# First feed-forward's loop in pairs of tiles, its rows turned by plain matmuls with the identity as the moving operand

## The chip, the core and the metric

The kernel runs on one core of a Trainium2 chip. Its engines work side by side, each on its own queue: TensorE (PE for matmuls, PEld for the loads of their stationary operand), VectorE (DVE), ScalarE (ACT), GpSimd (POOL) and SyncE (SP, which here only issues transfers). They wait for one another through semaphores. The metric is the device time of one execution in microseconds (us); lower is better.

## The reference

A two-layer Perceiver block in float32 on 64 x 32 = 2048 rows of 256 values: per layer a cross-attention, a self-attention and a routed feed-forward, each behind a layer norm and added to x. The change is in the first layer's feed-forward, which sends each row to one of 32 experts:

```python
logits = x_flat @ router_w.T + router_b
routed_idx = jnp.argmax(logits, axis=-1)
def expert_mlp(w1, b1, w2, b2):            # w1: 256 x 64, w2: 64 x 256
    h = jax.nn.relu(x_flat @ w1 + b1)
    return jax.nn.relu(h @ w2 + b2)
y_all = jax.vmap(expert_mlp)(weights1, bias1, weights2, bias2)
out_flat = y_all[routed_idx, jnp.arange(n)]
```

## The kernel before

The stages run one after the other: the small attentions of layer 0 (to about 275 us of the span), the first feed-forward (to 492 us), the cross-attention of layer 1, its self-attention, and the second feed-forward from about 1500 us to the end.

`routed_ffn0` has two blocks. The first (lines 771 to 934) normalises the rows, finds each row's expert, sorts the rows by expert into slots, and scatters them with their row numbers into `x_slots` in HBM. An expert's slots are padded to whole tiles of 128, so there are `TILES0` = 47 tiles whatever the routing.

The second block (lines 961 to 1064) is the loop over these tiles, written out in full. For each tile t:

- SP (lines 964 to 973) reads the tile's expert number into a register, starts the transfer of its weights (`WB`, 192.5 KB) and then that of the tile's rows (`XS`, 128.5 KB). There are `NB` = 8 buffers of each. From t = 8 on it first waits until `out(t - 8)` is done (s_y).
- PE (lines 1006 to 1012) goes `turn(t)`, `hidden(t-1)`, `out(t-2)`. `turn` is two transposes of 128 x 128 into PSUM (line 987). `hidden` is two matmuls over k with 64 stationary columns (line 996). `out` is one matmul with 65 rows and 256 moving columns (line 1003), the 65th row being the bias.
- DVE copies the turned rows to SBUF (line 1019) and works out, in two instructions, where each row goes (lines 1024 and 1031). ACT applies the two ReLUs (lines 1049 and 1056).
- POOL scatters the 128 rows of the result to `y_rows` in HBM (line 1063). When all have landed, SP reads them back in four parts (line 978) and DVE adds them to x (line 1041).

All data are float32, and a plain float32 matmul is two PE instructions, each with its own load of the stationary operand. A transpose is one. The trace counts these instructions, the listing of the program counts matmuls. The order on each engine is the order in which the code is written: no scheduler changes it.

Of the kernel before, what the change touches and what calls it, by code (L numbers as in the profile page):

```python
# [24 lines left out]
P = 128  # L25
# [683 lines left out]
TILES0 = (TOK + NE0 * (P - 1)) // P  # L709
# [3 lines left out]
def routed_ffn0(nc, tag, X, g, dram):  # L713
# [5 lines left out]
    with ExitStack() as ctx:  # L719
# [8 lines left out]
        HT = [sb(f"hidden_t{i}", [H0 + 1, P]) for i in range(2)]  # L728
# [3 lines left out]
        with ExitStack() as ctx2:  # L732
# [38 lines left out]
            with nc.Block() as block:  # L771
# [48 lines left out]
                def _(dve):  # L820
# [35 lines left out]
                    for i in range(2):  # L856
                        nc.vector.memset(HT[i][H0:H0 + 1, :], 1.0)
# [78 lines left out]
        with ExitStack() as ctx3:  # L936
            a3 = Scope(nc, ctx3, tag + "e")
            NB = 8
            XS = [a3.sb(f"xs{i}", [P, XE]) for i in range(NB)]
            WB = [a3.sb(f"w_expert{i}", [P, FW]) for i in range(NB)]  # L940
            XT = [a3.sb(f"xt{i}", [P, KT, P]) for i in range(2)]
            Y = [a3.sb(f"y{i}", [P, D]) for i in range(NB)]
            ID = [a3.sb(f"row{i}", [P, 1], U32) for i in range(NB)]
            PR = [a3.sb(f"pad_row{i}", [P, 1]) for i in range(2)]
            YR = a3.sb("y_rows", [P, TILES, D])
            s_xs = [a3.sem(f"slots_loaded{i}") for i in range(NB)]
            s_wb = [a3.sem(f"expert_loaded{i}") for i in range(NB)]
            s_ys = [a3.sem(f"y_scattered{i}") for i in range(NB)]
# [3 lines left out]
            pX = [a3.ps(f"pX{i}", [P, KT, P]) for i in range(2)]  # L952
            pH = [a3.ps(f"pH{i}", [H0, P]) for i in range(2)]
            pY = [a3.ps(f"pY{i}", [P, D]) for i in range(2)]
            N = TILES0

            def uses(t):

                return 16 * (t // NB + 1)

            with nc.Block() as block:
                @block.sync
                def _(sp):
                    for t in range(N):
                        i = t % NB
                        if t >= NB:
                            sp.wait_ge(s_y, t - NB + 1)
                        e = sp.value_load(E32[0:1, t:t + 1], min_val=0, max_val=NE0 - 1)
                        sp.dma_start(WB[i][:, :], dram["ffn0_w"][bass.ds(e, 1)].rearrange("a p n -> p (a n)")
                                     ).then_inc(s_wb[i], 16)  # L970
                        if t >= NB:
                            sp.wait_ge(s_id, t - NB + 1)
                        sp.dma_start(XS[i][:, :], xs[t * P:(t + 1) * P, :]).then_inc(s_xs[i], 16)
                    for i in range(NB):
                        sp.wait_ge(s_ys[i], 16 * len(range(i, N, NB)))
                    y = ys[1:1 + TOK, :].rearrange("(t p) d -> p t d", p=P)
                    for c in range(PASSES):
                        sp.dma_start(YR[:, c * TPC:(c + 1) * TPC, :], y[:, c * TPC:(c + 1) * TPC, :]
                                     ).then_inc(s_yr[c], 16)

                @block.tensor
                def _(pe):
                    def turn(t):
                        pe.wait_ge(s_xs[t % NB], uses(t))
                        wait(pe, s_te, t - 1)
# [5 lines left out]
                    def hidden(t):  # L991
                        pe.wait_ge(s_wb[t % NB], uses(t))
                        pe.wait_ge(s_te, t + 1)
                        wait(pe, s_hr, t - 1)
                        for k in range(KT):
                            mm = nc.tensor.matmul(pH[t % 2][:, :], WB[t % NB][:, k * H0:(k + 1) * H0],
                                                  XT[t % 2][:, k, :], start=(k == 0), stop=(k == KT - 1))
                        mm.then_inc(s_h, 1)

                    def out(t):  # L1000
                        pe.wait_ge(s_hr, t + 1)
                        wait(pe, s_ye, t - 1)
                        nc.tensor.matmul(pY[t % 2][:, :], HT[t % 2][:, :], WB[t % NB][0:H0 + 1, KT * H0:KT * H0 + D],
                                         start=True, stop=True).then_inc(s_y, 1)

                    for t in range(N + 2):
                        if t < N:
                            turn(t)
                        if 0 <= t - 1 < N:
                            hidden(t - 1)  # L1010
                        if t >= 2:
                            out(t - 2)

                @block.vector
                def _(dve):
                    def rows_across(t):
                        dve.wait_ge(s_t, t + 1)
                        wait(dve, s_h, t - 1)
                        nc.vector.tensor_copy(XT[t % 2][:, :, :], pX[t % 2][:, :, :]).then_inc(s_te, 1)

                    def pad_row(t):
                        row = XS[t % NB][:, D:XE]
                        wait(dve, s_id, t - 1)
                        nc.vector.tensor_scalar(PR[t % 2][:, :], row, 0.0, PAD[:, t:t + 1], ALU.is_equal, ALU.mult
                                                ).then_inc(s_pr, 1)

                    def row_known(t):
                        dve.wait_ge(s_pr, t + 1)
                        if t >= NB:
                            dve.wait_ge(s_ys[t % NB], uses(t - NB))  # L1030
                        nc.vector.tensor_tensor(ID[t % NB][:, :], PR[t % 2][:, :], XS[t % NB][:, D:XE], ALU.add
                                                ).then_inc(s_id, 1)

                    for t in range(N):
                        rows_across(t)
                        pad_row(t)
                        row_known(t)
# [6 lines left out]
                def _(act):  # L1044
                    for t in range(N + 1):
                        if t < N:
                            act.wait_ge(s_h, t + 1)
                            wait(act, s_y, t - 1)
                            nc.scalar.activation(HT[t % 2][0:H0, :], pH[t % 2][:, :], ACT.Relu,
                                                 bias=WB[t % NB][0:H0, FW - 1:FW]).then_inc(s_hr, 1)  # L1050
                        if t > 0:
                            u = t - 1
                            act.wait_ge(s_y, u + 1)
                            if u >= NB:
                                act.wait_ge(s_ys[u % NB], uses(u - NB))
                            nc.scalar.activation(Y[u % NB][:, :], pY[u % 2][:, :], ACT.Relu).then_inc(s_ye, 1)

                @block.gpsimd
                def _(pool):
                    for t in range(N):  # L1060
                        pool.wait_ge(s_ye, t + 1)
                        pool.wait_ge(s_id, t + 1)
# [1071 lines left out]
```

## Time and profile before

| what | before |
|---|---|
| median of 3 runs | 1969.39 us (1963.25 to 1969.78) |
| the profiled execution | 1963.34 us, span 1961.6 us |
| loop of the first feed-forward, first turned tile to last `out` | 354.1 to 478.9 us of the span |
| one tile in the steady loop | 2.62 us (PE from 404.79 to 407.42) |
| PE in the loop, 359 to 476 us | busy 117.00 of 117.00 us, granted clock 0.50 |
| DMA share in the loop | 0.56, 171 GB/s |

How to read it: busy time says that an engine has an instruction under way. The granted clock is the share of TensorE's full speed (2.4 GHz) that the chip gives; 0.50 is 1.2 GHz. "PEld" may overlap "PE", since the next stationary operand loads while a matmul streams.

### The profile page before, as it was taken

Reading aid. Unit: us, or ns where it says so; the run is one execution under the profiler, and the core shown is the slowest. Engines: PE = TensorE matmul, PEld = TensorE weight load, DVE = VectorE, ACT = ScalarE, POOL = GpSimd, SP = SyncE. Lnnn points to the kernel's source line nnn. Section 1 sums busy time; section 2 is a strip of 40 time slices with the busy share of each in tenths; the row PEclk is TensorE's granted clock in tenths of the full one; section 3 lists DMA queues with packets and bytes.
Section 4 is the critical chain, followed back from the end, with each engine's and each line's share of the span. In section 5 each row is a group of like instructions: output and inputs, shape, how many; then the busy total and the mean of one; then the engine's idle time right before and its main releaser. Section 6 shows DMA issues by size and latency. Waiting matters only on the chain. (4 is left out here: it accounts for less than half of the span.)

```text
span 1961.6 us, 39082 instructions
## 1 busy us (share of the span) xinstructions
PE 1629.3 (83%) x13714; PEld 1195.6 (61%) x13715; DVE 940.4 (48%) x2638; ACT 713.1 (36%) x1607; POOL 608.0 (31%) x584
## 2 busy tenths in 40 slices
PE   6788743797489999999999999776507999999997
PEld 4555533464387878788787878454404555566554
DVE  3577644222376757667575766267311222222222
ACT  4243311222365656566665656332101111111111
POOL 3355422233142515243342513244260111111111
PEclk9798865555699999999999999887558999999999
DMA  4000032554420313121121311100893111111111
GB/s 134 14 3 3 3 89 75 176 173 147 131 81 28 95 32 88 38 69 54 54 72 35 89 32 55 28 3 2 264 401 109 24 22 22 22 22 24 22 22 14
DMA packets 120211, 135.72 MB, mean 69 GB/s; under 512 B 18500, under 2 KB 113476, under 8 KB 118052
## 3 DMA queue, kind: packets, MB, share of 16 engines
q1 hardware_dynamic: 108884, 115.50, 19.5%
q0 software_dynamic: 10176, 17.65, 3.9%
q8 instruction: 75, 1.23, 0.3%
q10 hardware_dynamic: 1040, 1.05, 0.2%
q14 instruction: 36, 0.29, 0.0%
HBM read 102.92 MB, written 31.24 MB: 68 GB/s over the span
## 5 line engine op out<-in xcount | busy, mean ns | idle before, releaser
L1194 PE MATMUL L1x_pS<-L1x_ctx_t_parts,L1x_queries_to_context 128*128 128x258 f32 x1536 | 209.9, 287 | 1.0 <-DVE L1x_queries_to_context L1372 1.0
L1194 PE MATMUL L1x_pM<-L1x_qt_parts,L1x_ctx_parts 128*128 128x512 f32 x768 | 196.9, 405 | 11.6 <-DVE L1x_qt_parts L1421 10.0
L1544 POOL TENSOR_TENSOR L1x_ctx_t_parts<-L1x_ctx_t,L1x_ctx_t_parts 128x514 fp32r<-128x514 f32 x64 | 83.3, 1301 | 395.1 <-ACT L1x_ctx_t_parts L1497 395.0
L1194 PEld LDWEIGHTS L1x_pS<-L1x_ctx_t_parts,L1x_queries_to_context 128*128 128x128 f32 x1536 | 196.7, 191 | 5.7 <-issue 1.2
L1976 POOL DMA_INDIRECT out<-L1fe_y,L1fe_rows x39 | 60.7, 1558 | 423.3 <-DVE L1fe_y L2024 412.5
L1194 PEld LDWEIGHTS L1x_pM<-L1x_qt_parts,L1x_ctx_parts 128*128 128x128 f32 x768 | 140.7, 189 | 51.9 <-DVE L1x_qt_parts L1421 15.4
L1958 ACT ACTIVATE all_x<-L1fe_pG 128x512 f32<-128x512 f32 x78 | 46.6, 597 | 333.3 <-PE L1fe_pG L1906 333.3
L1511 ACT ACTIVATE L1x_probs<-L1x_pS,L1x_neg_max 128x257 f32<-128x257 f32 x256 | 121.5, 475 | 105.3 <-DVE L1x_neg_max L1414 101.4
L1929 PE MATMUL L1fe_pY<-L1f_w_experts,all_x 128*128 x624 | 144.9, 385 | 9.3 <-ACT all_x L1966 9.2
L1906 PE MATMUL L1fe_pG<-L1f_w_experts,all_x 128*128 x312 | 148.6, 599 | 1.2 <-DVE all_x L1986 1.2
L1906 PE MATMUL L1fe_pU<-L1f_w_experts,all_x 128*128 x312 | 147.4, 595 | 0.0
L1929 PEld LDWEIGHTS L1fe_pY<-L1f_w_experts,all_x 128*128 128x128 f32 x624 | 115.3, 190 | 32.5 <-issue 18.4
L2017 DVE COPY all_x<-L1fe_pH 128x512 f32<-128x512 f32 x39 | 27.0, 692 | 225.0 <-PE L1fe_pH L1916 225.0
L1421 DVE TENSOR_TENSOR L1x_qt_parts<-L1x_pA,L1x_qt_parts 128x512 fp32r<-128x512 f32 x128 | 87.2, 686 | 72.7 <-ACT L1x_qt_parts L1469 72.7
L1414 DVE TENSOR_REDUCE L1x_neg_max<-L1x_pS 128x1 f32<-128x257 f32 x256 | 106.1, 418 | 20.9 <-PE L1x_pS L1194 20.8
L1906 PEld LDWEIGHTS L1fe_pU<-L1f_w_experts,all_x 128*128 128x128 f32 x312 | 56.7, 191 | 78.6 <-issue 78.5
L651 POOL TENSOR_TENSOR L_s<-L_s,L_mx 128x512 f32<-128x512 f32 x48 | 53.1, 1123 | 159.6 <-DVE L_mx L524 159.1
L1431 DVE TENSOR_SCALAR L1x_probs<-L1x_probs,L1x_recips 128x257 f32<-128x257 f32 x256 | 95.5, 416 | 4.6
L1906 PEld LDWEIGHTS L1fe_pG<-L1f_w_experts,all_x 128*128 128x128 f32 x312 | 59.6, 192 | 60.3 <-issue 58.4
L1535 POOL TENSOR_TENSOR L1x_ctx_parts<-L1x_ctx,L1x_ctx_parts 128x512 fp32r<-128x512 f32 x64 | 82.0, 1281 | 46.0 <-ACT L1x_ctx_parts L1503 46.0
L1372 DVE SCALAR_TENSOR_TENSOR L1x_queries_to_context<-L1x_pS,L1x_queries_to_context 128x256 fp32r<-128x256 f32 x160 | 57.1, 417 | 64.6 <-ACT L1x_queries_to_context L1458 63.7
L1258 PE MATMUL L1x_pA<-all_ident,L1x_probs 128*128 128x128 f32 x512 | 70.3, 275 | 18.5 <-DVE L1x_probs L1431 18.5
(242 smaller groups left out, 3040.7 us busy)
## 6 DMA issues: line engine op xcount, KB each, us to landing
L1x_ctx_t<-in_ctxT SPq DMA_DIRECT2D x64, 257.0 KB, 2.7
L1x_ctx<-in_ctx SPq DMA_DIRECT2D x64, 256.0 KB, 2.7
L1f_w_experts<-in_ffn_gu SPq DMA_DIRECT2D x8, 2048.0 KB
L0fe_w_expert<-in_ffn_w SPq DMA_DIRECT2D x47, 192.5 KB, 2.4
L1x_ctx_last_rows<-in_ctx_last SPq DMA_DIRECT2D x64, 128.0 KB, 3.1
L1f_w_experts<-in_ffn_d SPq DMA_DIRECT2D x8, 1024.0 KB
x_slots<-L0fr_zeros SPq DMA_DIRECT2D x1, 6039.5 KB, 24.7
L0fe_xs<-x_slots SPq DMA_DIRECT2D x47, 128.5 KB, 2.5
```

The costliest lines, as they stand in the source:

```text
L1194: mm = nc.tensor.matmul(out, lhs(x), rhs(y), start=(first and n == 0), stop=(last and n == len(PARTS) - 1))
L1258: mm = nc.tensor.transpose(pA[k][:, t * P:(t + 1) * P], PRv[:, i, t, k * P:(k + 1) * P], g["ident"][:, :])
L1372: ins = nc.vector.scalar_tensor_tensor(out=Gr[:, 1, m, :, h * L:(h + 1) * L], in0=src, scalar=XD ** -0.5, in1=Gr[:, 0, m, :, h * L:(h + 1) ...
L1414: nc.vector.tensor_reduce(NM[:, i, t:t + 1], pS[t][:, 0:SK], AX.X, ALU.max, negate=True).then_inc(s_nm, 1)
L1421: nc.vector.tensor_tensor(PTr[:, 1, k, :], pA[k][:, :], PTr[:, 0, k, :].bitcast(F32), ALU.subtract).then_inc(s_plo, 1)
L1431: nc.vector.tensor_scalar(PRv[:, i, t, :], PRv[:, i, t, :], RC[:, i, t:t + 1], None, ALU.mult).then_inc(s_p, 1)
L1511: nc.scalar.activation(PRv[:, i, t, :], pS[t][:, 0:SK], ACT.Exp, bias=NM[:, i, t:t + 1], accum_out=SM[:, i, t:t + 1]).then_inc(s_e, 1)
L1535: nc.gpsimd.tensor_tensor(CXr[:, i, 1], CX[:, i, :, :], CXr[:, i, 0].bitcast(F32), ALU.subtract).then_inc(s_cxl, 1)
L1544: nc.gpsimd.tensor_tensor(CTr[:, i, 1, :, 0:SK], CT[:, :, :], CTr[:, i, 0, :, 0:SK].bitcast(F32), ALU.subtract).then_inc(s_ctl, 1)
L1906: mm = nc.tensor.matmul(bank[n][:, :], XST[:, i, k, :], W[:, bass.ds(e * WE + (k * 2 * F1 + off + n * 512), 512)], start=(k == 0), stop=(k ...
L1929: mm = nc.tensor.matmul(pY[:, :], HT[:, f, :], W[:, bass.ds(e * WE + (GU + f * D), D)], start=(f == 0), stop=(f == FT1 - 1))
L1976: pool.indirect_dma_start(out, bass.IndirectOffsetOnAxis(ap=ID[:, t:t + 1], axis=0), Y[:, t % 2, :], None, bounds_check=P + TOK - 1, oob_i ...
```

## The change

The loop now steps over 24 pairs of tiles. `TILES0` is rounded up to an even number, 48.

- PE: `turn(u)` turns the four 128 x 128 blocks of a pair with `nc.tensor.matmul`, the rows as the stationary operand and the identity as the moving one. `hidden(u)` is four matmuls and `out(u)` two. The wait for each tile's weights now stands inside `hidden`'s loop over the two tiles.
- SP: two register loads and two transfers of weights (192.5 KB each), then one transfer of the pair's rows (257 KB). There are `PB` = 4 pair buffers, and from u = 4 on SP waits until `out(u - 4)` is done.
- DVE: one copy of 512 columns, and two instructions on two columns each for the row numbers. ACT: two first ReLUs (each has its own bias) and one second ReLU of 512 columns. POOL: two scatters as before, behind one wait.

```diff
-TILES0 = (TOK + NE0 * (P - 1)) // P
+TILES0 = -(-(TOK + NE0 * (P - 1)) // (2 * P)) * 2
...
-                    for t in range(N):
-                        i = t % NB
-                        if t >= NB:
-                            sp.wait_ge(s_y, t - NB + 1)
-                        e = sp.value_load(E32[0:1, t:t + 1], min_val=0, max_val=NE0 - 1)
-                        sp.dma_start(WB[i][:, :], dram["ffn0_w"][bass.ds(e, 1)].rearrange("a p n -> p (a n)")
-                                     ).then_inc(s_wb[i], 16)
-                        if t >= NB:
-                            sp.wait_ge(s_id, t - NB + 1)
-                        sp.dma_start(XS[i][:, :], xs[t * P:(t + 1) * P, :]).then_inc(s_xs[i], 16)
...
+                    for u in range(N):
+                        if u >= PB:
+                            sp.wait_ge(s_y, u - PB + 1)
+                        for t in (2 * u, 2 * u + 1):
+                            e = sp.value_load(E32[0:1, t:t + 1], min_val=0, max_val=NE0 - 1)
+                            sp.dma_start(WB[t % NB][:, :], dram["ffn0_w"][bass.ds(e, 1)].rearrange("a p n -> p (a n)")
+                                         ).then_inc(s_wb[t % NB], 16)
+                        if u >= PB:
+                            sp.wait_ge(s_id, u - PB + 1)
+                        sp.dma_start(XS[u % PB][:, :, :], xs[2 * u * P:(2 * u + 2) * P, :].rearrange("(j p) d -> p j d", p=P)
+                                     ).then_inc(s_xs[u % PB], 16)
...
-                        for k in range(KT):
-                            mm = nc.tensor.transpose(pX[t % 2][:, k, :], XS[t % NB][:, k * P:(k + 1) * P],
-                                                     g["ident"][:, :])
...
+                        for j in range(2):
+                            for k in range(KT):
+                                mm = nc.tensor.matmul(pX[u % 2][:, j, k, :], XS[u % PB][:, j, k * P:(k + 1) * P],
+                                                      g["ident"][:, :], start=True, stop=True)
...
+                    def hidden(u):
+                        pe.wait_ge(s_te, u + 1)
+                        wait(pe, s_hr, u - 1)
+                        for j in range(2):
+                            w = WB[(2 * u + j) % NB]
+                            pe.wait_ge(s_wb[(2 * u + j) % NB], 16 * uses(u))
+                            for k in range(KT):
+                                mm = nc.tensor.matmul(pH[u % 2][:, j, :], w[:, k * H0:(k + 1) * H0],
+                                                      XT[u % 2][:, j, k, :], start=(k == 0), stop=(k == KT - 1))
...
+                    def out(u):
+                        pe.wait_ge(s_hr, u + 1)
+                        wait(pe, s_ye, u - 1)
+                        for j in range(2):
+                            mm = nc.tensor.matmul(pY[u % 2][:, j, :], HT[u % 2][:, j, :],
+                                                  WB[(2 * u + j) % NB][0:H0 + 1, KT * H0:KT * H0 + D],
+                                                  start=True, stop=True)
...
+                            for j in range(2):
+                                ins = nc.scalar.activation(HT[u % 2][0:H0, j, :], pH[u % 2][:, j, :], ACT.Relu,
+                                                           bias=WB[(2 * u + j) % NB][0:H0, FW - 1:FW])
...
+                            nc.scalar.activation(Y[v % PB][:, :, :], pY[v % 2][:, :, :], ACT.Relu).then_inc(s_ye, 1)
...
+                    for t in range(TILES0):
+                        u, j = t // 2, t % 2
+                        if j == 0:
+                            pool.wait_ge(s_ye, u + 1)
+                            pool.wait_ge(s_id, u + 1)
+                        pool.indirect_dma_start(ys, bass.IndirectOffsetOnAxis(ap=ID[u % PB][:, j:j + 1], axis=0),
+                                                Y[u % PB][:, j, :], None).then_inc(s_ys[u % PB], 16)
```

PE's queue near the start of the loop, before the change. L987 is `turn`, L996 `hidden`, L1003 `out`; the sizes are the result's, and x2 counts matmuls:

```order
L996 MATMUL L0fe_pH<-L0fe_xt,L0fe_w_expert 64x128 x2
L987 MATMUL L0fe_pX<-all_ident,L0fe_xs 128x128 x2
L996 MATMUL L0fe_pH<-L0fe_xt,L0fe_w_expert 64x128 x2
L1003 MATMUL L0fe_pY<-L0fe_w_expert,L0f_hidden_t 128x256
L987 MATMUL L0fe_pX<-all_ident,L0fe_xs 128x128 x2
```

The same place after the change, where L990 is `turn`, L1001 `hidden` and L1009 `out`:

```order
L1001 MATMUL L0fe_pH<-L0fe_xt,L0fe_w_expert 64x128 x4
L990 MATMUL L0fe_pX<-all_ident,L0fe_xs 128x128 x4
L1001 MATMUL L0fe_pH<-L0fe_xt,L0fe_w_expert 64x128 x4
L1009 MATMUL L0fe_pY<-L0fe_w_expert,L0f_hidden_t 128x256 x2
L990 MATMUL L0fe_pX<-all_ident,L0fe_xs 128x128 x4
```

The order of the three steps is kept, each step covers two tiles, and the four in `turn` are now plain matmuls.

SP's queue in the steady loop before: register load, weights, rows of one tile, and the next tile's.

```order
L968 TENSOR_LOAD L0f_tile_expert
L968 ISA x2
L969 ISA
L969 DMA L0fe_w_expert<-in_ffn_w 128x385
L973 DMA L0fe_xs<-x_slots 128x257
```

And after, for one pair (L969 is now the register load, L970 the weights, L974 the rows):

```order
L969 TENSOR_LOAD L0f_tile_expert
L969 ISA x2
L970 ISA
L970 DMA L0fe_w_expert<-in_ffn_w 128x385
L969 TENSOR_LOAD L0f_tile_expert
L969 ISA x2
L970 ISA
L970 DMA L0fe_w_expert<-in_ffn_w 128x385
L974 DMA L0fe_xs<-x_slots 128x2x257
```

The transfer of the rows stands behind two register loads and two transfers of weights, where it stood behind one of each.

## Rows read from the trace of the kernel before

**Rows 1.** The page: PE's busy share and granted clock in 40 slices of 49 us.

```profile
PE   6788743797489999999999999776507999999997
...
PEclk9798865555699999999999999887558999999999
```

**Rows 2.** Busy time by stretch: engines (instructions), clock, DMA share, GB/s.

```profile
60.00:68.00 8.00, 7.38 (x31) 5.37 (x18) 4.51 (x8) 1.26 (x2) 3.06 (x3) 0.52 0.00 0
68.00:80.00 12.00, 12.00 (x128) 7.50 (x129) 11.17 (x30) 7.89 (x14) 8.18 (x10) 1.00 0.04 13
...
359.00:476.00 117.00, 117.00 (x357) 74.48 (x356) 31.01 (x132) 33.30 (x90) 42.04 (x44) 0.50 0.56 171
```

**Rows 3.** Waits, 359 to 476 us: who for whom, us, times, longest.

```profile
PEld L0fe_pH L996 <- issue: 15.2, 45, 0.7
PEld L0fe_pY L1003 <- issue: 14.9, 45, 0.3
```

**Rows 4.** Timeline of one tile: start, length, engine, line.

```profile
404.79 0.63 PE L987 MATMUL L0fe_pX<-all_ident,L0fe_xs 128*128 128x128 f32 x2
...
405.04 0.38 ACT L1056 ACTIVATE L0fe_y<-L0fe_pY 128x256 f32<-128x256 f32 x1 [0.79 <-PE L0fe_pY L1003]
...
405.36 1.12 PE L996 MATMUL L0fe_pH<-L0fe_xt,L0fe_w_expert 128*64 128x128 f32 x4
405.46 0.42 DVE L1019 COPY L0fe_xt<-L0fe_pX 128x256 f32<-128x256 f32 x1 [1.89 <-PE L0fe_pX L987]
405.69 0.96 POOL L1063 DMA_INDIRECT y_rows<-L0fe_y,L0fe_row  x1 [1.67 <-ACT L0fe_y L1056]
405.72 0.34 SPq L969 DMA_DIRECT2D L0fe_w_expert<-in_ffn_w  x1
...
406.40 1.22 PE L1003 MATMUL L0fe_pY<-L0fe_w_expert,L0f_hidden_t 65*128 65x256 f32 x2
...
407.42 0.42 PE L987 MATMUL L0fe_pX<-all_ident,L0fe_xs 128*128 128x128 f32 x1
```

**Rows 5.** Timeline of PE in the router, 300 to 320 us.

```profile
310.74 0.64 PE L806 MATMUL L0fr_pC<-L0fr_onehot,L0fr_ones 128*128 128x128 f32 x2
311.17 3.46 PE L797 MATMUL L0fr_pL<-L0fr_router_w,L0fr_xt 128*128 128x32 f32 x16
```

**Rows 6.** Timeline of PE around a rise of the clock, 65 to 76 us.

```profile
64.66 3.37 PE L367 MATMUL L_psR<-L_L0x_wo,L_o_t 128*128 128x256 f32 x8
67.86 3.60 PE L354 MATMUL L_psR<-L_xt,L_L0x_wq 128*128 128x512 f32 x8
71.30 3.60 PE L354 MATMUL L_psR<-L_ct,L_L0x_wk 128*128 128x512 f32 x8
74.73 1.46 PE L367 MATMUL L_psS<-L_L0x_wv,L_ct 128*128 128x256 f32 x6
```

**Rows 7.** Timeline of SP and PE where the loop begins.

```profile
351.83 0.43 SPq L973 DMA_DIRECT2D L0fe_xs<-x_slots  x1
353.04 0.35 SPq L969 DMA_DIRECT2D L0fe_w_expert<-in_ffn_w  x1
...
354.14 0.69 PE L987 MATMUL L0fe_pX<-all_ident,L0fe_xs 128*128 128x128 f32 x2 [35.70 <-DMA L0fe_xs<-x_slots]
```

**Rows 8.** The page's DMA issues: count, KB each, median us to landing.

```profile
L1x_ctx_t<-in_ctxT SPq DMA_DIRECT2D x64, 257.0 KB, 2.7
...
L0fe_w_expert<-in_ffn_w SPq DMA_DIRECT2D x47, 192.5 KB, 2.4
```

**Rows 9.** The transfer of the tile's rows by itself: landing, min/median/max.

```profile
DMA to landing us min/median/max: 2.3/2.5/4.7
```

**Rows 10.** Timeline of the loop's end.

```profile
476.81 2.08 PE L1003 MATMUL L0fe_pY<-L0fe_w_expert,L0f_hidden_t 65*128 65x256 f32 x4
...
479.99 0.96 POOL L1063 DMA_INDIRECT y_rows<-L0fe_y,L0fe_row  x1 [0.30 <-issue]
```

**Rows 11.** The page's costliest groups: one activation of 512 columns on ACT.

```profile
L1958 ACT ACTIVATE all_x<-L1fe_pG 128x512 f32<-128x512 f32 x78 | 46.6, 597 | 333.3 <-PE L1fe_pG L1906 333.3
```

More of the change, by code:

```diff
@@ L951, in routed_ffn0, with uses @@
             s_yr, s_x = [a3.sem(f"y_loaded{c}") for c in range(PASSES)], a3.sem("x_updated")
[L952 to L959, printed above, removed]
+            pX = [a3.ps(f"pX{i}", [P, 2, KT, P]) for i in range(2)]
+            pH = [a3.ps(f"pH{i}", [H0, 2, P]) for i in range(2)]
+            pY = [a3.ps(f"pY{i}", [P, 2, D]) for i in range(2)]
+            N = TILES0 // 2
+            def uses(u):
+                return u // PB + 1
             with nc.Block() as block:
@@ L1000, in out, with turn @@
[L1000 to L1012, printed above, removed]
+                    def turn(u):
+                        pe.wait_ge(s_xs[u % PB], 16 * uses(u))
+                        wait(pe, s_te, u - 1)
+                        for j in range(2):
+                            for k in range(KT):
+                                mm = nc.tensor.matmul(pX[u % 2][:, j, k, :], XS[u % PB][:, j, k * P:(k + 1) * P],
+                                                      g["ident"][:, :], start=True, stop=True)
+                        mm.then_inc(s_t, 1)
@@ new lines, in out @@
+                    def out(u):
[5 more added lines that the diff above has]
+                                                  start=True, stop=True)
+                        mm.then_inc(s_y, 1)
+                    for u in range(N + 2):
+                        if u < N:
+                            turn(u)
+                        if 0 <= u - 1 < N:
+                            hidden(u - 1)
+                        if u >= 2:
+                            out(u - 2)
@@ L1014, in _ @@
                 @block.vector
                 def _(dve):
[L1016 to L1031, printed above, removed]
+                    def rows_across(u):
+                        dve.wait_ge(s_t, u + 1)
+                        wait(dve, s_h, u - 1)
+                        nc.vector.tensor_copy(XT[u % 2][:, :, :, :], pX[u % 2][:, :, :, :]).then_inc(s_te, 1)
@@ new lines, in pad_rows, with rows_known @@
+                    def pad_rows(u):
+                        wait(dve, s_id, u - 1)
+                        nc.vector.scalar_tensor_tensor(out=PR[u % 2][:, :], in0=XS[u % PB][:, :, D], scalar=0.0,
+                                                       in1=PAD[:, 2 * u:2 * u + 2], op0=ALU.is_equal, op1=ALU.mult
+                                                       ).then_inc(s_pr, 1)
+                    def rows_known(u):
+                        dve.wait_ge(s_pr, u + 1)
+                        if u >= PB:
+                            dve.wait_ge(s_ys[u % PB], 32 * uses(u - PB))
+                        nc.vector.tensor_tensor(ID[u % PB][:, :], PR[u % 2][:, :], XS[u % PB][:, :, D], ALU.add
@@ L1032, in row_known @@
                                                 ).then_inc(s_id, 1)
[L1034 to L1037, printed above, removed]
+                    for u in range(N):
+                        rows_across(u)
+                        pad_rows(u)
+                        rows_known(u)
                     for c in range(PASSES):
```

60 lines of the change are left out of this document (22 added, 38 removed).

## The prediction

> **What bounds the kernel now.** I read the clock and busy slices first, then the stretches, then the waits of the loop, then one period of its timeline, and last its beginning and end. Four slices, from 294 to 490 us, show a 5 for the clock, while most of the kernel has a 9 [rows 1]. Inside the loop of the first feed-forward PE is busy 117.00 of 117.00 us at a granted clock of 0.50, which is 1.2 GHz, and the DMA share is 0.56 [rows 2]. So the loop is bound by PE at its lower clock, and nothing else is near its limit: POOL has 42 of 117 us, ACT 33, DVE 31.
>
> One tile takes 2.62 us, from 404.79 to 407.42: `turn` 0.57, `hidden` 1.04, `out` 1.02 [rows 4]. A float32 matmul with 128 moving columns is two instructions of 0.21 us: in the router such a one takes 310.74 to 311.17, 0.43 us, with a full 128 x 128 stationary operand and at the same clock [rows 5]. By this, streaming takes 2 x 0.21 in `turn` (a transpose is one instruction), 4 x 0.21 in `hidden`, 2 x 0.43 in `out`: 2.13 us. The other 0.49 us are starts: the first weight load of `hidden` and of `out` stands idle about 0.33 us each time before it begins, 45 times each [rows 3], and part of that is not covered.
>
> **The change, part by part, at the clock of 0.50.** For a pair, `turn` becomes 4 plain matmuls, 8 x 0.213 = 1.70 us where four transposes stream 0.85. `hidden` has 8 x 0.213 = 1.70, `out` 4 x 0.427 = 1.71. That is 5.11 us of streaming, and 0.49 us of starts once per pair, not twice: 5.60 us. The wait for the second tile's weights inside `hidden` isn't in the old trace. It costs nothing if its load runs ahead, and at most what the first one costs, 1.04 - 0.85 = 0.19 us. I take 5.7 and keep 5.6 and 5.8. Two tiles cost 5.24 us now. With the rounding to 48 tiles the loop is 24 x 5.7 = 136.8 us against 47 x 2.62 = 123.1: **13.7 us more** (11.3 to 16.1). So the plain matmuls add 24 x 0.85 = 20.4 us, the pairing gives 24 x 0.49 = 11.8 back less up to 4.6 for the new wait, and the 48th tile costs about 2.6.
>
> The rows show this price: 0.21 us for a transpose of 128 columns, 0.43 for the plain matmul. The Trainium skill says the same as a rule (Perfetto Trace Analysis, Transposes): a logical transpose should be done as a transpose and not as a standard matmul. By that rule alone the change loses; it is the first rival below.
>
> **The clock.** What could pay is the clock. Between 64.66 and 67.86 us eight matmul instructions of 256 columns take 0.40 us each, from 71.30 to 74.73 eight of 512 columns take 0.43: twice the rate, and the clock goes from 0.52 in the one stretch to 1.00 in the next [rows 2, 6]. Before that rise PE ran full 128 x 128 float32 matmuls without a break. The loop is as busy, but `hidden` uses 64 of the array's 128 columns and `out` 65 of its 128 rows; only the transposes, 0.57 of 2.62 us, use all of it, and the clock stays at 0.50 [rows 2, 4]. After the change 1.70 of 5.7 us are full-array work, in one piece. Whether that lifts the clock no row of the old trace decides, since it has no such mix. I think it does more often than not.
>
> A loop that is 78% plain matmuls by the timeline stays at 0.50 [rows 2, 4]. The Trainium skill (TensorE: Matmul & The Clock Gate, PE-mode transpose) says that transposes do not bring the clock up because they don't count as PE-busy in the same way. By it the new loop, all plain, would run at 1.00; the trace doesn't contradict this, but neither do the transposes explain the low clock alone.
>
> **What is next late at the higher clock.** At 1.00 PE needs 2.56 us of streaming and up to 0.49 of starts, say 3.0 us a pair. Then the transfers decide. SP may begin with pair u when `out(u-4)` is done, and that is PE's iteration u-2. `turn(u)` opens iteration u, so there is one iteration between, where the tile loop had five. Before, SP's transfer of weights starts 405.72 - 405.04 = 0.68 us after `out` is done (ACT's start marks it) [rows 4]. It takes 0.34; the next one starts 0.78 us after the previous issue ends (351.83 + 0.43 to 353.04) [rows 7]; after that come 0.35 and about 0.04 to the rows' transfer. So this starts 0.68 + 0.34 + 0.78 + 0.35 + 0.04 = 2.19 us after `out(u-4)`. A transfer of 257 KB lands in 2.7 us [rows 8], so 4.9 us in all. The old transfers of rows landed in 2.3 to 4.7 us [rows 9], and three now leave together, so up to 2.19 + 4.7 = 6.9. I take 5.2. PE's work of 3.0 us and this delay of 5.2 fill two iterations, so a pair takes (3.0 + 5.2) / 2 = **4.1 us** (3.95 with 4.9, 4.95 with 6.9). At 0.50 the same is (5.7 + 5.2) / 2 = 5.45, below 5.7: there the transfers stay hidden. POOL's two scatters (1.9 us and one idle 0.30 [rows 4, 10]), DVE (a copy of twice the columns, at most 2 x 0.42 [rows 4], and two short instructions) and ACT (33.30 us for some 45 tiles [rows 2] is 1.5 a pair, and its 512 columns take 0.60 [rows 11]) all fit in 4.1.
>
> With PE now waiting for transfers in every pair the clock may fall again at times. I take 20 pairs at 4.1 and 4 at 5.7: 82.0 + 22.8 = 104.8 us, against 123.1: **18.3 less**.
>
> **Beginning and end, for every case.** The first rows' transfer stands behind one more register load and transfer of weights: it was issued at 351.83, now at 351.83 + 1.21 + 0.39 = 353.4, and lands 0.2 later still: 1.8 to 2 us [rows 7, 8]. At the end the last scatter now starts 1.10 us after the last `out` (476.81 + 2.08 to 479.99). After the change come a ReLU of 0.60, some 0.3 to POOL's start, one scatter of 0.96 and 0.30 between: 2.2, so 1.1 more [rows 10, 11]. Together **3.1 us more**. The zeroed slots and DVE's tables grow from 47 tiles to 48; the zeros are written before the scatters and beside the router's work, so I take nothing.
>
> **The sum.** The forecast is -18.3 + 3.1 = -15.2 us. The profiled execution took 1963.3 us (span 1961.6 and 1.7 around it), which is the low end of the three runs, 1963.25 to 1969.78; the median is 1969.4. I take the middle between execution and median, 1966.4, and get **1951 us**. By the execution alone it is 1948, by the median 1954. Its own range is 1943 (all 24 pairs at 4.0: -27 + 3, from 1966.4) to 1957.
>
> **Rivals.**
> - The clock stays at 0.50. Then nothing pays for the plain matmuls: +13.7 + 3.1 = +16.8, **1983 us** (14 to 19 more). This is slower, and it is decided by one thing, the clock in the loop: as long as it reads 0.50 throughout, each pair takes 5.6 to 5.8 us. For it: the loop was 100% busy and never rose. Against it: the full-array work in a row is now three times as long.
> - The clock comes and goes. Each rise makes PE outrun the transfers, it waits, and the clock falls. With 8 pairs at 4.1 and 16 at 5.7 the loop is 124.0, +0.9, and with the ends +4: **1970 us**. For it: the delay of 4.9 to 6.9 us is longer than PE's 3.0. Against it: the stretch at 68 to 80 us keeps 1.00, but there PE is busy all the time [rows 2].
> - The clock rises and the transfers take the bound at their worst, 4.95 us a pair: 24 x 4.95 = 118.8, -4.3 + 3.1 = -1: 1965 us, so the same as before. I count it with the second.
>
> **Chances.** 0.45 for the forecast, 0.31 for the clock at 0.50, 0.24 for the two between. What a measurement of this kernel can tell from no change is about 0.5%, 10 us. The forecast gives nearly all of "faster" (0.45), the second rival and its like "same" (0.24), the first "slower" (0.31). The cases have both signs, so the range goes from the forecast's low end to the first rival: 1942 to 1984.
>
> **What would show it.** Right: a clock well above 0.50 in the loop, `turn` streaming 0.85 us at it, PE waiting for the rows' transfer before `turn`, pairs near 4.1 us, and the loop about 107 us from first to last. Wrong: 0.50 throughout with pairs of 5.7 us and no wait for DMA; or a wait that I have priced at nothing, such as DVE's for the scatters of four pairs before, which would then stand ahead of `rows_across`. If a plain matmul in `turn` takes other than 0.21 us per instruction at 0.50, the first sum is wrong.

## The result and the profile after

| | before | after |
|---|---|---|
| median of 6 runs each | 1967.73 us (1962.01 to 1971.87) | 1984.38 us (1978.98 to 1987.62) |
| ratio, 95% interval | | 1.0083 [1.0060, 1.0105] |
| the profiled execution | 1963.34 us, span 1961.6 | 1983.56 us, span 1981.5 |
| loop, first `turn` to last `out` | 124.7 us, clock 0.50 | 129.4 us, mean clock 0.75 |
| results read back (SP, line 978, after 980) | from 482.5 us | from 489.3 us |
| cross-attention, first matmul to last | 735.5 us | 743.4 us |

The change makes the kernel slower by 16.65 us, where 15 us less were forecast. Two places show in the profile: the loop and its ends (+6.8 us) and, unforeseen, the cross-attention behind it, whose code is the same (+7.9 us).

**The clock.** From the page after, PE's busy share and granted clock in 40 slices of 49.5 us, to be laid beside [rows 1]:

```profile
PE   6778843676389999999999999786606999999997
...
PEclk9798855776699999999999999887557999999999
```

The three slices from 347 to 495 us now read 7, 7, 6 for the clock and 6, 7, 6 for PE; before, they read 5, 5, 5 and 7, 9, 7. So the clock did rise, and PE, which was never idle inside the loop before, now is. The same by stretches of 20 us, with the columns of [rows 2]:

```profile
360.00:380.00 20.00, 16.72 (x85) 14.02 (x84) 4.47 (x15) 4.25 (x11) 5.75 (x6) 0.76 0.49 144
380.00:400.00 20.00, 15.59 (x80) 12.51 (x80) 3.68 (x12) 4.85 (x12) 7.67 (x8) 0.83 0.64 185
400.00:420.00 20.00, 14.72 (x75) 11.55 (x74) 2.90 (x10) 4.85 (x12) 7.67 (x8) 0.84 0.71 200
420.00:440.00 20.00, 17.53 (x81) 14.33 (x81) 3.58 (x13) 4.85 (x12) 5.82 (x7) 0.73 0.53 153
440.00:460.00 20.00, 16.01 (x72) 12.72 (x71) 3.64 (x12) 4.32 (x12) 7.60 (x8) 0.74 0.58 166
460.00:480.00 20.00, 15.43 (x68) 12.56 (x68) 2.76 (x9) 4.16 (x10) 6.61 (x7) 0.71 0.41 124
```

Each row begins with the length, 20 us, and then PE's busy time. No stretch is at 1.00 or at 0.50, and in none is PE busy all the time. The records of the clock show eight rises and eight falls in the loop, and the loop spends half of its time at either level. Each fall stands in one of PE's waits or at most 1.4 us behind its end, and these waits are of 1.4 to 3.3 us. DMA has more to give than in any of these rows, as an experiment shows below.

**The wait.** The waits of the loop, 355 to 484 us: who for whom, us in total, times, longest. They answer to [rows 3]:

```profile
PE L0fe_pX L990 <- DMA L0fe_xs<-x_slots: 62.7, 15, 37.5
PEld L0fe_pX L990 <- DMA L0fe_xs<-x_slots: 31.4, 16, 3.7
ACT L0fe_y L1066 <- PE L0fe_pY L1009: 17.2, 24, 1.4
POOL y_rows L1075 <- issue: 6.7, 22, 0.3
PEld L0fe_pY L1009 <- issue: 5.4, 23, 0.3
PEld L0fe_pH L1001 <- issue: 3.1, 12, 0.7
```

Of PE's 62.7 us, 37.5 are the wait ahead of the first tile. The other 25.2 stand before 14 of the 23 later pairs, about 1.8 us each, and all of them are for the transfer of rows. Nobody waits for weights. The small starts of `hidden` and `out` ("issue") have shrunk from 15.2 and 14.9 us to 3.1 and 5.4, and they are fewer, as pairing should do.

**Two pairs.** The timeline from 419.7 to 434.2 us (start, length, engine, line), in answer to [rows 4]:

```profile
419.75 1.97 PE L1001 MATMUL L0fe_pH<-L0fe_xt,L0fe_w_expert 128*64 128x128 f32 x8
...
421.65 2.08 PE L1009 MATMUL L0fe_pY<-L0fe_w_expert,L0f_hidden_t 65*128 65x256 f32 x4
...
423.52 1.92 PE L990 MATMUL L0fe_pX<-all_ident,L0fe_xs 128*128 128x128 f32 x8
...
425.37 1.97 PE L1001 MATMUL L0fe_pH<-L0fe_xt,L0fe_w_expert 128*64 128x128 f32 x8
...
427.26 1.22 PE L1009 MATMUL L0fe_pY<-L0fe_w_expert,L0f_hidden_t 65*128 65x256 f32 x4
...
428.52 0.60 ACT L1066 ACTIVATE L0fe_y<-L0fe_pY 128x512 f32<-128x512 f32 x1 [0.53 <-PE L0fe_pY L1009]
429.21 1.44 SPq L970 DMA_DIRECT2D L0fe_w_expert<-in_ffn_w  x2
...
429.50 1.16 PE L990 MATMUL L0fe_pX<-all_ident,L0fe_xs 128*128 128x128 f32 x8 [1.01 <-DMA L0fe_xs<-x_slots]
430.58 1.09 PE L1001 MATMUL L0fe_pH<-L0fe_xt,L0fe_w_expert 128*64 128x128 f32 x8
...
430.70 0.46 SPq L974 DMA_DIRECT2D L0fe_xs<-x_slots  x1
...
431.60 1.13 PE L1009 MATMUL L0fe_pY<-L0fe_w_expert,L0f_hidden_t 65*128 65x256 f32 x4
...
434.19 2.00 PE L990 MATMUL L0fe_pX<-all_ident,L0fe_xs 128*128 128x128 f32 x8 [1.45 <-DMA L0fe_xs<-x_slots]
```

From 419.75 to 425.37 PE runs `hidden`, `out` and `turn` at the low clock without a wait: 5.62 us, in which `turn` has 1.85 us (423.52 to 425.37) for its eight instructions. During the `out` at 427.26 the clock rises, and from 429.50 PE streams all three parts in 3.2 us. After that PE stands idle for 1.45 us, until the rows land that SP asked for at 430.70, and it goes on at the low clock again (2.00 us for the same eight instructions). SP's request left 430.70 - 428.52 = 2.18 us after `out(u-4)` was done; the forecast had 2.19. From 428.52 to the next `turn` are 5.67 us, where the forecast took 5.2. The landing of the rows' transfer by itself over the whole loop, in answer to [rows 9]:

```profile
DMA to landing us min/median/max: 2.8/3.5/5.9
```

**The end of the loop**, in answer to [rows 10]: `out` ends at 480.08 + 3.78 = 483.86, the last scatter starts at 486.86.

```profile
480.08 3.78 PE L1009 MATMUL L0fe_pY<-L0fe_w_expert,L0f_hidden_t 65*128 65x256 f32 x8
...
483.90 0.60 ACT L1066 ACTIVATE L0fe_y<-L0fe_pY 128x512 f32<-128x512 f32 x1 [1.11 <-PE L0fe_pY L1009]
484.33 0.96 POOL L1075 DMA_INDIRECT y_rows<-L0fe_y,L0fe_row  x1 [0.30 <-issue]
485.59 0.96 POOL L1075 DMA_INDIRECT y_rows<-L0fe_y,L0fe_row  x1 [0.30 <-issue]
486.86 0.96 POOL L1075 DMA_INDIRECT y_rows<-L0fe_y,L0fe_row  x1 [0.30 <-issue]
489.34 2.03 SPq L980 DMA_DIRECT2D L0fe_y_rows<-y_rows  x4
```

### The profile page after: what moved, and what is told of

Read it like the earlier page. It is cut to its first block and busy times, and to the rows that moved or that the text cites. A ratio compares the mean times of both kernels' runs of the same rounds, so it can differ in the third digit from the quotient of the medians.

```text
span 1981.5 us, 39005 instructions
## 1 busy us (share of the span) xinstructions
PE 1611.5 (81%) x13818; PEld 1200.9 (61%) x13819; DVE 929.4 (47%) x2569; ACT 706.7 (36%) x1585; POOL 609.1 (31%) x585
## 5 line engine op out<-in xcount | busy, mean ns | idle before, releaser
L1206 PEld LDWEIGHTS L1x_pM<-L1x_qt_parts,L1x_ctx_parts 128*128 128x128 f32 x768 | 141.7, 190 | 51.9 <-DVE L1x_qt_parts L1433 15.2
L1941 PEld LDWEIGHTS L1fe_pY<-L1f_w_experts,all_x 128*128 128x128 f32 x624 | 116.4, 191 | 32.8 <-issue 18.3
L990 PE MATMUL L0fe_pX<-all_ident,L0fe_xs 128*128 128x128 f32 x192 | 38.2, 362 | 62.7 <-DMA L0fe_xs<-x_slots 62.7
## 6 DMA issues: line engine op xcount, KB each, us to landing
L0fe_w_expert<-in_ffn_w SPq DMA_DIRECT2D x48, 192.5 KB, 3.0
```

Source lines behind the costliest of these rows:

```text
L1206: mm = nc.tensor.matmul(out, lhs(x), rhs(y), start=(first and n == 0), stop=(last and n == len(PARTS) - 1))
L1941: mm = nc.tensor.matmul(pY[:, :], HT[:, f, :], W[:, bass.ds(e * WE + (GU + f * D), D)], start=(f == 0), stop=(f == FT1 - 1))
```

## The experiments

All times below are medians with their lowest and highest run; ratios are to the kernel before on the same chip, whose own median was 1969.48 us beside the first four kernels, 1967.29 beside the next four and 1965.73 beside the last three.

### 1. How far the transfers run ahead

**e1_deep_prefetch**, the changed kernel with twice the buffers:

```diff
-            NB = 8
+            NB = 16
```

> The changed kernel with twice the buffers (NB = 16 weights, PB = 8 pairs), so SP runs up to seven pairs ahead of PE instead of three; PE's instructions are the same. Theory A (the prefetch distance ate the gain: rows land 5.7 us after out(u-4), with one iteration of cover): the waits of turn for its rows (62.7 us in the loop of the changed kernel, 37.5 of them before the first tile) go, the clock stays at 1.00 for most of the loop, a pair takes 3.1 to 3.5 us, the loop some 85 to 92 us from first turn to last out against 130; time about 1942 us. Theory B (these matmuls cannot hold the clock even when PE is fed): the waits go, but the clock still falls for about half of the loop, pairs average 4.4 us, loop about 108 us, time about 1962 us.

Measured: 1934.82 us (1929.41 to 1941.39), ratio 0.9826 [0.9791, 0.9861]. The loop takes 76.4 us, 2.97 a pair in its middle, with one rise of the clock. Its stretches:

```profile
360.00:380.00 20.00, 17.43 (x100) 15.12 (x100) 5.46 (x18) 4.26 (x11) 4.77 (x5) 0.76 0.85 249
380.00:400.00 20.00, 20.00 (x135) 17.39 (x135) 5.68 (x20) 8.49 (x21) 12.66 (x15) 1.00 0.97 315
400.00:420.00 20.00, 20.00 (x136) 17.35 (x135) 6.33 (x21) 8.10 (x21) 13.33 (x14) 1.00 0.97 316
```

PE is busy all the time at 1.00, and the DMA share is 0.97 at 315 GB/s. So the number of buffers alone made the wait, and with it the falls of the clock: 53 us of the loop hang on one number. Of these, 24 are waits (25.2 us after the first tile in the changed kernel, 1.4 here) and 29 are the clock: PE is busy for 104.2 us of the changed loop and for 75.0 of this one, with the same instructions. The landing of the rows' transfer is even longer here (median 4.4 us), and hidden.

**e5_rows_first**, the changed kernel with SP's transfer of rows moved ahead of the two of weights:

```diff
                     for u in range(N):
                         if u >= PB:
                             sp.wait_ge(s_y, u - PB + 1)
+                        if u >= PB:
+                            sp.wait_ge(s_id, u - PB + 1)
+                        sp.dma_start(XS[u % PB][:, :, :], ...).then_inc(s_xs[u % PB], 16)
                         for t in (2 * u, 2 * u + 1):
                             ...
-                        if u >= PB:
-                            sp.wait_ge(s_id, u - PB + 1)
-                        sp.dma_start(XS[u % PB][:, :, :], ...).then_inc(s_xs[u % PB], 16)
```

> The changed kernel with the pair's rows transferred before its two weights; buffers as changed (four pairs). The rows' transfer then starts about 0.1 us after out(u-4) and not 2.18, and lands after some 3.0 to 3.5 us. Theory A (a pair takes half of the sum of PE's work and the delay from out(u-4) to the rows' landing): delay 3.3 to 3.7, PE's work 3.1 at the high clock, 3.3 to 3.5 us a pair; the waits for rows go almost entirely, the clock stays up, loop 85 to 92 us, time about 1943 us. It could be that hidden then waits for its weights, which start 1.5 us later but have an iteration more. Theory B (the depth of four pairs is too little whatever the order, since the bytes of a pair need the time): loop above 110 us, time above 1965 us.

Measured: 1940.96 us (1935.31 to 1946.42), ratio 0.9860 [0.9828, 0.9893]. The loop takes 88.8 us, clock 0.93. PE alone, 402 to 410 us:

```profile
402.49 1.16 PE L990 MATMUL L0fe_pX<-all_ident,L0fe_xs 128*128 128x128 f32 x8 [0.99 <-DMA L0fe_xs<-x_slots]
403.58 1.09 PE L1001 MATMUL L0fe_pH<-L0fe_xt,L0fe_w_expert 128*64 128x128 f32 x8
404.60 1.13 PE L1009 MATMUL L0fe_pY<-L0fe_w_expert,L0f_hidden_t 65*128 65x256 f32 x4
405.57 1.06 PE L990 MATMUL L0fe_pX<-all_ident,L0fe_xs 128*128 128x128 f32 x8
...
409.03 1.16 PE L990 MATMUL L0fe_pX<-all_ident,L0fe_xs 128*128 128x128 f32 x8 [0.33 <-DMA L0fe_xs<-x_slots]
```

With the same four buffers the rows are now asked for at the moment `out(u-4)` is done (its requests at 405.76 and 408.73 stand beside ACT's starts at 405.77 and 408.74, where there were 2.18 us between), and the delay is that of the landing alone, 3.6 us (median) in place of 5.7. The two pairs shown take 6.54 us (402.49 to 409.03), 3.27 each; from the fifth `turn` to the last the mean is 3.67. Half of PE's work and the delay, (3.08 + 3.6) / 2 = 3.34, is 9% under that mean. Nothing but the delay was shortened, and with it went most of the waits (7.6 us after the first are left of 25.2) and all falls of the clock but one, at 421 us. So the loop hangs on the way from `out` over SP and the transfer to `turn` two iterations later.

### 2. What lifts the clock: pairs or plain matmuls

**e2_pairs_transposed** and **e4_deep_transposed**: the changed kernel, and e1, with `turn` in the transpose mode:

```diff
-                                mm = nc.tensor.matmul(pX[u % 2][:, j, k, :], XS[u % PB][:, j, k * P:(k + 1) * P],
-                                                      g["ident"][:, :], start=True, stop=True)
+                                mm = nc.tensor.transpose(pX[u % 2][:, j, k, :], XS[u % PB][:, j, k * P:(k + 1) * P],
+                                                         g["ident"][:, :])
```

> The changed kernel with transposes in turn again; pairs, buffers and order as changed. Theory A (the plain matmuls lift the clock): 0.50 throughout, turn streams 0.85 us in place of 1.70, PE's work 4.75 us a pair, and since rows land 5.7 us after out(u-4) a pair takes (4.75 + 5.7) / 2 = 5.2 us; loop about 128 us, time about 1981 us, the same as the changed kernel. Theory B (pairing alone lifts it): clock 0.7 to 0.8 in the loop as in the changed kernel and pairs of 4.6 to 5.0 us, time about 1975 us.

> e1 with transposes in turn: pairs, deep prefetch, no plain matmul for the turning. Theory A (plain matmuls needed for the clock): 0.50, no waits for rows, a pair takes 4.75 us, loop about 118 us, time about 1965 us, 25 us above e1. Theory B (pairs alone lift the clock once PE is fed): as e1 or a little faster, about 1940 us.

Measured: e2 1983.49 us (1978.69 to 1988.58), ratio 1.0081 [1.0051, 1.0112]; e4 1927.71 us (1924.74 to 1933.69), 0.9785 [0.9760, 0.9809]. The row of e2's loop, then of e4's:

```profile
360.00:470.00 110.00, 88.75 (x347) 64.19 (x348) 20.25 (x66) 25.50 (x64) 38.47 (x40) 0.67 0.62 179
```

```profile
381.00:429.00 48.00, 43.46 (x265) 32.24 (x264) 15.52 (x50) 19.69 (x49) 31.57 (x33) 1.00 0.94 304
```

The clock rises without a single plain matmul in `turn`: nine times in e2, and once, to stay, in e4. So with pairs it comes up without them, and there they only cost: e4's loop takes 73.7 us against 76.4 in e1, and its median is 7 us lower on the same chip, though the two intervals overlap. In e4 the transfers, not PE, are at their limit (PE 43.5 of 48 us, DMA 0.94).

The Trainium skill (TensorE: Matmul & The Clock Gate, PE-mode transpose) has it that transposes do not count for the clock like other matmuls. These two runs don't bear that out as a reason to avoid them: with a quarter of its matmul instructions in `turn`, all transposes, e4 keeps 1.00. The Trainium skill's other rule (Perfetto Trace Analysis, Transposes) is to leave logical transposes to the transpose mode; the loops of e4 and e1, 73.7 and 76.4 us, agree.

**e3_tiles_plain** is the counterpart: the kernel before, by tiles, with plain matmuls in `turn`.

```diff
-                        mm = nc.tensor.transpose(pX[t % 2][:, k, :], XS[t % NB][:, k * P:(k + 1) * P], g["ident"][:, :])
+                        mm = nc.tensor.matmul(pX[t % 2][:, k, :], XS[t % NB][:, k * P:(k + 1) * P], g["ident"][:, :],
+                                              start=True, stop=True)
```

> The kernel before with plain matmuls in turn (two float32 matmuls with the identity moving), tiles one by one with 8 buffers. Theory A (the clock is lifted by plain full-array work however it is cut): clock near 1.00 in the loop, prefetch five tiles deep hides the transfers, a tile takes 1.6 to 1.9 us, time about 1930 us. Theory B (it takes the longer stretch of turn that pairs give): clock 0.50, a tile takes 2.62 + 0.43 = 3.05 us, loop 20 us longer than before, time about 1988 us.

Its four executions gave 1925.65, 1926.55, 1985.11 and 1989.77 us, with nothing between, so a median says nothing. A second profile of it, **e3b_tiles_plain_again**, caught the other kind.

> Tiles one by one with plain matmuls, for a second profile, since its four executions took 1926, 1927, 1985 and 1990 us. Theory A (it is the loop's clock alone, which is lifted in some executions and not in others): either a loop of 82 us at 1.00 and 1925 us in all, or a loop of about 143 us (3.05 us a tile) at 0.50 and 1985 to 1990 us, nothing between. Theory B (a disturbance elsewhere): the loop takes 82 us in either case.

It took 1989.52 us. The loops of the two profiles:

```profile
360.00:430.00 70.00, 69.76 (x416) 53.87 (x416) 29.50 (x126) 30.89 (x83) 39.05 (x41) 1.00 0.89 271
```

```profile
360.00:495.00 135.00, 134.61 (x443) 102.26 (x443) 31.73 (x135) 32.41 (x87) 40.28 (x42) 0.50 0.51 151
```

The same program ran its loop once in 82.1 us, at 1.00 but for its first 5 us, and once in 144.6 us at 0.50, PE busy in both times for all but 0.4 us of the stretch shown. The cross-attention behind took 735.5 and 735.6 us, so the difference lies in the loop. Why it goes the one way or the other stays open. Three things can be said. The eight tile buffers hardly let PE wait at the high clock. At 0.50 the plain matmuls cost (144.6 - 124.7) / 47 = 0.42 us a tile, 0.85 a pair: the forecast's term to the hundredth. And in the tile loop plain matmuls are not only a cost: with them two of five executions took about 1926 us, while all 36 of the kernel before, with transposes, took 1958 to 1973 us. So the forecast's idea, that plain matmuls help the clock up, has something for it here, without the pairs; what in them does it no run shows, nor what in the pairs does it.

**a1_after_again** and **b1_before_again** are second profiles of the two kernels.

> The changed kernel, for a second profile. Both theories: loop 127 to 134 us with the clock going up and down in it and the waits for rows. Theory A: cross-attention anywhere from 735 to 744 us, depending on the short falls of the clock. Theory B: 743 to 744 again.

> The kernel before, for a second profile. Its first profiled execution took 1963.3 us while most of its executions take about 1969.5. Theory A (some 6 us come and go outside the loop, with short falls of the clock in the cross-attention and the self-attention): the loop again takes 124.7 us at 0.50, the cross-attention 741 to 744 us instead of 735.5 with 2 to 4 short falls of the clock instead of one, and the self-attention 143 to 145 instead of 140.2. Theory B (those stages are longer after the change because of the change): 735.5 and 140.2 again, and any difference sits in the loop.

They took 1976.04 and 1969.55 us. After again has a loop of 124.9 us at a mean clock of 0.80, with eight rises and 28.3 us of waits after the first: the coming and going is not an accident of one execution. Before again has 124.8 us at 0.50. The self-attention behind, 140.2 us in the first profile of before and 144.6 in that of after, takes 143.3 in the second of before: most of that difference comes and goes without the change.

### 3. The cross-attention

In the ten profiles so far, cross-attention took 735.5 to 735.8 us with the tile loop (before, b1, e3, e3b), at either clock in the loop, and 741.1 to 743.9 with the pairs (after, a1, e1, e2, e4, e5). Its instructions are the same in both. Where ScalarE ends a pass of the loop over passes (`COMPARE_BRANCH`, six of them), before and after; the columns are count, ns min/median/max, first and last start:

```profile
L1161 ACTq COMPARE_BRANCH  x6: 40/45/54, 692.6 to 1136.9; - x6
```

```profile
L1173 ACTq COMPARE_BRANCH  x6: 40/45/54, 698.6 to 1150.9; - x6
```

Five passes take 444.3 us before and 452.3 after, 1.6 us more each. ScalarE right behind the branch, before and then after:

```profile
692.40 0.69 ACT L1475 ACTIVATE L1x_mixed_context<-L1x_pM,L1x_ctx_last_t 128x512 f32<-128x512 f32 x1 [4.25 <-PE L1x_pM L1194]
692.99 0.61 ACT L1503 CAST L1x_ctx_parts<-L1x_ctx 128x512 fp32r<-128x512 f32 x1
693.50 1.21 ACT L1449 ACTIVATE L1x_qt_parts<-L1x_pS,L1x_bq 128x256 fp32r<-128x256 f32 x3
```

```profile
698.42 0.69 ACT L1487 ACTIVATE L1x_mixed_context<-L1x_pM,L1x_ctx_last_t 128x512 f32<-128x512 f32 x1 [4.26 <-PE L1x_pM L1206]
699.01 0.61 ACT L1515 CAST L1x_ctx_parts<-L1x_ctx 128x512 fp32r<-128x512 f32 x1
701.60 1.20 ACT L1461 ACTIVATE L1x_qt_parts<-L1x_pS,L1x_bq 128x256 fp32r<-128x256 f32 x3 [1.98 <-PE L1x_pA L1230]
```

Before, the next activation follows at once. After, ScalarE is idle for 1.98 us. The view puts this down to PE's `L1x_pA`, but the activation reads `L1x_pS`, and before it starts at 693.50, when PE has not begun with `L1x_pA` (693.84). The transfers of cross-attention show what else differs: queue 14 brings instructions in packets of 8 KB, 12 of them before, 36 after.

```profile
q14 instruction: 12, 0.10, 0.0%
```

```profile
q14 instruction: 36, 0.29, 0.1%
```

So the guess: ScalarE fetches code again in every pass, depending on where its loop lies in its instruction stream. Ahead of cross-attention the traces count 433 executed ScalarE instructions before and 369 after (two tiles share the second ReLU and the waits). Three kernels move the loop back, or away, and do nothing else; they put n spare activations of one column ahead of the first feed-forward's loop, where ScalarE is idle:

```diff
                 @block.scalar
                 def _(act):
+                    for i in range(64):
+                        nc.scalar.activation(SPARE[:, i:i + 1], g["ident"][:, 0:1], ACT.Relu)
```

> The changed kernel with 64 spare ScalarE activations of one column each (their result is read by nobody) ahead of the first feed-forward's loop, while ScalarE is idle there. In the traces so far ScalarE executes 433 instructions ahead of cross-attention in the kernel before and 369 in the changed one; with the spare ones it is 433 again. Theory A (the 5.5 to 8 us that all six profiles with pairs lose in cross-attention, 741.1 to 743.9 against 735.5 to 735.8 us, come from where ScalarE's instructions then lie: the loop that repeats them fetches code again in every pass, about 36 instruction packets against 12): cross-attention takes 735.6 within 0.5, the packets there fall to about 12, and the time is 6 to 8 us under the changed kernel's, 1977 (1971 to 1981), if the spare ones themselves are hidden. Theory B (something else that pairs leave behind, for instance when the first chunk's rows arrive or the state of the transfers): cross-attention stays at 741 to 744, and the time at 1984.

> Pairs with the transpose mode and sixteen weight buffers, the fastest so far (1927.71, cross-attention 743.9), with 68 spare ScalarE activations of one column ahead of the first feed-forward's loop: 365 instructions ahead of cross-attention become 433, as in the kernel before. Theory A (place of the code): cross-attention 735.6 instead of 743.9, the time 8 us lower, 1920 (1915 to 1924). Theory B: cross-attention 742 to 744 and 1928 as before.

> The kernel before with the same 64 spare activations: 433 instructions ahead of cross-attention become 497. It is the counterpart: nothing of the pairs is in it. Theory A, if the packets of 8192 bytes hold 128 instructions of 64 bytes and the place counts modulo such a packet, 64 more is the same as 64 fewer: cross-attention rises from 735.6 to 741 to 744, with about 36 instruction packets in it, and the time by 6 to 8 us, to about 1975. Theory B (the pairs are the cause, in whatever way): cross-attention stays at 735.6 and the time at 1968.

| kernel | ScalarE instructions ahead | q14 packets | cross-attention | median | ratio |
|---|---|---|---|---|---|
| before | 433 | 12 | 735.5 us | 1967.73 | 1 |
| after | 369 | 36 | 743.4 | 1984.38 | 1.0083 [1.0060, 1.0105] |
| p1, after + 64 | 433 | 12 | 733.2 | 1974.26 (1972.95 to 1979.01) | 1.0052 [1.0033, 1.0071] |
| p3, before + 64 | 497 | 36 | 741.9 | 1973.06 (1967.40 to 1978.29) | 1.0041 [1.0025, 1.0056] |
| e4 | 365 | 36 | 743.9 | 1927.71 | 0.9785 [0.9760, 0.9809] |
| p2, e4 + 68 | 433 | 12 | 735.5 | 1918.95 (1916.29 to 1926.59) | 0.9774 [0.9750, 0.9798] |

The branch rows of p1 and p3, and one row of p1 behind its branch, in the columns above:

```profile
L1176 ACTq COMPARE_BRANCH  x6: 40/45/54, 701.0 to 1144.3; - x6
...
701.85 1.57 ACT L1464 ACTIVATE L1x_qt_parts<-L1x_pS,L1x_bq 128x256 fp32r<-128x256 f32 x4
```

```profile
L1164 ACTq COMPARE_BRANCH  x6: 40/45/54, 694.4 to 1145.1; - x6
```

Five passes take 443.3 us in p1 and 450.7 in p3. In the branch rows of the other kernels they take 444.3, 444.4 and 443.2 with tiles (e3, b1, e3b), 443.1 in p2, and 450.2 to 452.5 with pairs. Moving the code by 64 or 68 instructions turns the stall on and off, in both directions, with the packets beside it. The times of the packets fit too: in after, e4 and p3 the first one of queue 14 behind each of the five branches that go back starts 0.9 to 1.2 us after it, and ScalarE is idle for 1.7 to 2.0 us there; in before, p1 and p2 no packet starts within 4 us behind a branch. So 5.5 to 8 us of the kernel's time depend on how much code stands ahead of a loop 150 us later. The Trainium skill (Runtime: NRT & Kernel Launch, Instruction fetch mechanics) says that prefetch of code is sequential, and that a taken branch to a target outside the two blocks held makes the engine wait for a fetch; the packets and the idle 1.98 us behind the branch agree. In time only p3 against before was measured side by side. The medians of p1 and p2 lie 10.1 and 8.8 us under those of after and e4, but that of the kernel before beside them was lower too, by 2.0 and 3.7, and in both cases the intervals of the two ratios overlap; what the move is worth is read from the cross-attention's own time. p1 also has the longest self-attention of all profiles, 147.6 us, for which there is no explanation.

p2 is the fastest of all kernels here, 2.3% under the kernel before.

## Why the prediction was wrong

The forecast was 1951 us with a loop shorter by 18.3; it took 1984.38. By its steps:

- **Streaming and starts: right.** At the low clock PE's work on a pair is 5.62 us (forecast 5.6 to 5.8), `turn` 1.85 of it (forecast 1.70 for its streaming alone). The price of plain matmuls came out as 0.85 us a pair, no engine waits for weights, and at 1.00 PE's work is 3.08 us a pair in e5 (forecast 3.0).
- **That the clock rises: right, but the reason given isn't what the pairs needed.** The forecast put it down to full-array plain matmuls. e2 and e4 rise without them, so that the rise was forecast for them is in part luck; in the tile loop the same matmuls brought it in two of five executions (e3).
- **When SP asks for the rows: right**, 2.18 us against 2.19.
- **The landing: too short.** "I take 5.2" for the delay rests on 2.7 us of cross-attention's transfers [rows 8]. Here three transfers leave within 2 us, and the rows' one, the last, lands in 3.5 (median): 2.18 + 3.5 = 5.7. By the forecast's own formula that makes a pair (3.0 + 5.7) / 2 = 4.35 at 1.00, not 4.1.
- **The step that failed: "I take 20 pairs at 4.1 and 4 at 5.7".** From the fourth `turn` on the pairs took 4.6 to 6.4 us, 5.35 in the mean, and the loop had a mean clock of 0.75. 20 x 4.35 + 4 x 5.7 = 110 us would have been the loop even with the right delay. The waits were about as forecast, 25.2 us against 20 x (4.1 - 3.0) = 22; what was mis-sized is PE's busy time, 104.2 us against 20 x 3.0 + 4 x 5.7 = 82.8, because the clock was low for half of the loop and not for 4 pairs. The wait and the clock go together: a late transfer idles PE for 1.8 us in the mean, and around these waits the clock falls, eight times; with the waits shortened (e5) or gone (e1) so are the falls. The forecast had seen both numbers (a delay of 4.9 to 6.9 against 3.0 of work) and still gave most pairs the high clock. Its second rival had the mechanism and gave it 8 pairs at the high clock and 1970 us; for the loop that was 124.0 us, against 129.4 and 124.9 in two profiles.
- **The ends: +2.2, forecast +3.1.** The first `turn` starts 0.3 us later (forecast 1.9), the last scatter starts 3.0 us after the last `out` where it was 1.1 (forecast 2.2), because three scatters still have to start, not one.
- **Not seen at all: the cross-attention.** 5.5 to 8 us come from the place of ScalarE's code. With it held still (p1) the change costs 1.0052 [1.0033, 1.0071], 8.5 us between the medians, and that is near the loop and its ends, +6.8. p1's 1974 is close to the second rival's 1970. That 1984 is also the first rival's number, 1983, is chance: its clock of 0.50 throughout no profile of the pairs shows.

Of the 16.65 us, then, 6.8 are the loop and its ends, 5.5 to 8 the code's place; the 2 to 4 left are within the spread of the runs, about 9 us for either kernel, and the self-attention, which took 140.2 and 144.6 us in the two profiles, is where some of them show.

## What to carry to other kernels

When tiles are grouped, count how many iterations ahead the transfers are asked for, and compare request plus landing, under the loop's own load, with the work of that many iterations at the high clock: eight tiles of buffers became four pairs, and one iteration's lead where there had been five. Test the two halves of a combined change apart: here pairs with transposes and sixteen buffers (e4) were worth 2%, the plain matmuls cost time in the pairs and lifted the clock now and then in the tiles, and with too few buffers neither could be seen. And when a later stage with unchanged code changes its time, look at the instruction packets and at what follows the loop's branch before seeking a cause in the data.

## What the runs showed of the hardware

- A loop whose PE is busy without a break ran with the same program once at 1.00 but for its first 5 us (e3, 82.1 us) and once at 0.50 from end to end (e3b, 144.6 us). Busy time alone does not tell the clock.
- Waits of 0.9 to 3.3 us in a loop, 25.2 in all, went with a clock that fell and rose eight times; with 7.5 us of waits in all (e4, 0.7 us each in the mean) it rose once and stayed at 1.00.
- Instruction packets came again in every pass of a hardware loop, 36 in place of 12. ScalarE then stood idle for 1.7 to 2.0 us behind the branch, a pass of 89 us took 1.2 to 1.6 us longer, and 64 instructions more or fewer ahead of the loop switched it on or off.
- Sixteen DMA engines at a share of 0.97 moved 315 GB/s with transfers of 192 and 257 KB and scattered rows; the rows' transfer of 257 KB then landed in 4.4 us, against 2.7 in cross-attention.
